# A one-launch attention and expert kernel: its attention phase in another order over five engines

## The chip, the cores and the metric

One core of a Trainium2 chip runs the whole program. The metric is the device time of one execution in microseconds (us). The kernel before took 904.66 us (median of 3 runs, 904.51 to 906.7).

## The reference

The input is 128 rows of 128 tokens. A token's position is its distance to the last separator in its row plus 2, or 1 behind a padding token, so that only 129 rows of the table can ever occur. The program makes use of that.

```python
h = table[positions(x)]                       # (128, 128, 256)
h = h + attention(layernorm(h))               # 16 heads of 16, softmax over the 128 rows of x, per column
h = h + experts(layernorm(h))                 # top 6 of 8 gated experts, and a shared one
```

In attention the sequence runs over the 128 rows of x, column by column. For column b the scores depend only on which of the 129 positions stand there. So the kernel computes the exponentials of 129 x 129 scores per head once (ET), counts how often each position occurs in each column (`count`), and gets the softmax's sum and its weighted values for column b as products of ET with the counts and with the values scaled by the counts.

## The kernel before, in words

All work is written out by hand per engine; five instruction streams are tied by semaphores, and the order in a stream is the order of its code.

**First stage.** SyncE (SP) loads the table, x, and the weights, then issues one DMA of 8.4 MB that fills the row buffer `rows_dram` (line 440). GpSimd sets constants. TensorE runs filling products on zeros (`fill`, line 478), transposes the normalised table, makes Q and K (line 502) in four quads, scores (511), the counts of columns 0 to 55 out of one-hot tiles (528), the small values `v_small` (536), the full values (539), the transposes of the exponentials (`turn`, 545), the query of position 129 (555) and its value (557), and sums for the small columns (576). ScalarE copies Q and K out, makes the exponentials (877) and copies transposed parts (882 to 895); VectorE makes positions, one-hots (1075), maxima (1087) and adds biases.

**Small groups.** Column b can only have positions up to b + 2, so columns go in groups of 8. Groups 0 to 6 (G1 = 7) have at most 64 positions and use half the array (line 605). For each group, values are scaled by the counts of its 8 columns: four copies on ScalarE (`cv_small_part`, 891) and four on GpSimd (1419), in two buffers. TensorE makes 16 products into PSUM (605). VectorE normalises (1133), makes the next inverse (1116) and, behind groups 0 to 3, two one-hots each for the groups 7 to 14 (`hots`, 1081); GpSimd makes group 15's (1390). TensorE then transposes the group before (`small_transposes`, 590), and ScalarE copies that to `ctxT` (913). Behind group 4 TensorE counts all late columns (627, 72 one-column products) and VectorE copies the counts. The key of position 129 is turned in behind group 1 (611, 613). Then come the sums `den` (634).

**Large groups.** Groups 7 to 15 work the same way with the full array, in four slots q of four heads: products (779), a transposition step of the group before (647), VectorE's normalisation (1229) and inverse (1210), ScalarE's five copies scaled by counts (`cv_part`, 921) and GpSimd's three (1429), and ScalarE's four copies to `ctxT` (`columns_out`, 971). Beside that the expert weights are split in a high part (ScalarE, `weights_high`, 941 to 949) and a low part (VectorE, `weights_low`, with its places in `LOWS`; two pieces on GpSimd, 1434). `specials` (1147) prepares position 129 for group 15.

**Chunks.** 22 chunks of 384 rows follow: projection, norm, router, ten blocks of gate and up products (three matmuls each), the down products. Per block ScalarE makes silu and `hid_hi` (1007), VectorE the product (1305), GpSimd `hid_lo` (1468) and the row fetches of a later chunk (`fetch_rows`, 1398 and 1400). The first chunk is written as its own case.

The lines that say the order of the small groups on ScalarE:

```python
for g in range(G1):
    if g + 2 < G1:
        cv_small_part(g + 2)
    ...
    small_columns_out(g)
```

## Time and profile before

| | |
|---|---|
| median of 3 runs | 904.66 us |
| profiled execution | 907.06 us |
| its span | 905.3 us |
| mean granted TensorE clock | 0.992 |
| TensorE busy | 884.4 us (98%) |
| VectorE, GpSimd, ScalarE busy | 704.0, 544.4, 323.9 us |

The profile is of one execution, whose own time is longer than its span, the time between its first and last instruction. PE is TensorE, DVE is VectorE, ACT is ScalarE, POOL is GpSimd. Busy time is summed; "idle before <-releaser" is how long an engine had nothing running before that instruction and whose semaphore came last. The granted clock is given as a share of 2.4 GHz.

### The profile page before, as it was taken

To read this page: it belongs to the slowest core of one execution; us is meant where nothing else is said; L and a number is where in the kernel's file an instruction comes from. 1 tells how busy PE (TensorE), PEld (TensorE's weight loads), DVE (VectorE), ACT (ScalarE), POOL (GpSimd) and SP (SyncE) were. 2 spreads that over 40 slices of the span, in tenths; PEclk is the share of its full clock that TensorE was granted. 3 is DMA by queue.
4 is the path that set the end of the run, shared out by engine and by line. 5 is a ranking of instruction groups with operands and counts; after the bars stand their busy time and mean duration, and the time that the engine had idled before them with its cause. 6 is when DMAs were issued, how large, how long until landed. Compare 5 with 4: busy or idle time off the path is not lost.

```text
span 905.3 us, 17970 instructions
## 1 busy us (share of the span) xinstructions
PE 884.4 (98%) x6367; PEld 853.9 (94%) x6367; DVE 704.0 (78%) x1733; ACT 323.9 (36%) x720; POOL 544.4 (60%) x580
## 2 busy tenths in 40 slices
PE   7798999999999999999999999999999999999998
PEld 5698989999999999999999999999999999999998
DVE  4847777878878878778788788788787787887875
ACT  3548533233233332332333333333333323323232
POOL 5844653666666566566566666665665665666643
PEclk9989999999999999999999999999999999999999
DMA  8900010121221221222212212212212122122122
GB/s 321 357 2 1 18 31 7 47 81 47 83 76 47 83 71 53 84 54 69 88 38 81 81 46 82 75 51 82 71 54 82 42 83 82 43 82 77 47 70 72
DMA packets 33277, 66.96 MB, mean 74 GB/s; under 512 B 4706, under 2 KB 23652, under 8 KB 32804
## 3 DMA queue, kind: packets, MB, share of 16 engines
q1 hardware_dynamic: 23300, 39.77, 11.8%
q0 software_dynamic: 9312, 25.44, 10.8%
q8 instruction: 52, 0.85, 0.4%
q10 hardware_dynamic: 576, 0.59, 0.2%
q14 instruction: 37, 0.30, 0.1%
HBM read 31.96 MB, written 33.82 MB: 73 GB/s over the span
## 4 chain that ended last, share of the span: by engine, by line
PE 94%; ACT 3%; DVE 1%; issue 1%; POOL 0%; DMA 0%; SPq 0%; DVEq 0%; POOLq 0%
PE psum L660 28%; PE psum L662 27%; PE psum L661 27%; PE psum L779 2%; PE psum L692 2%; PE psum L647 1%; ACT region L921 1%; PE psum L590 1%; PE psum L605 1%; PE psum L702 1%; PE psum L704 1%; PE psum L502 1%; PE psum L627 1%; PE psum L634 0%; ACT wgu_hi L949 0%
## 5 line engine op out<-in xcount | busy, mean ns | idle before, releaser
L1468 POOL TENSOR_TENSOR hid_lo<-region,hid_hi 128x384 fp32r<-128x384 f32 x220 | 223.7, 1017 | 242.8 <-ACT hid_hi L1007 242.1
L660 PE MATMUL psum<-xT_hi,wgu_hi 128*128 128x384 f32 x880 | 296.0, 336 | 0.0
L661 PE MATMUL psum<-xT_lo,wgu_hi 128*128 128x384 f32 x880 | 295.6, 336 | 0.0
L662 PE MATMUL psum<-xT_hi,wgu_lo 128*128 128x384 f32 x880 | 295.5, 336 | 0.0
L1007 ACT ACTIVATE hid_hi<-region 128x384 fp32r<-128x384 f32 x220 | 115.7, 526 | 411.4 <-DVE region L1305 399.6
L660 PE MATMUL psum<-wdn_hi,hid_hi 128*128 128x256 f32 x660 | 192.6, 292 | 2.0 <-POOL hid_lo L1468 1.4
L662 PE MATMUL psum<-wdn_hi,hid_lo 128*128 128x256 f32 x660 | 186.0, 282 | 0.0
L661 PE MATMUL psum<-wdn_lo,hid_hi 128*128 128x256 f32 x660 | 185.8, 281 | 0.0
L660 PEld LDWEIGHTS psum<-xT_hi,wgu_hi 128*128 128x128 f32 x880 | 165.9, 188 | 0.3 <-ACT ctxT L971 0.3
L661 PEld LDWEIGHTS psum<-xT_lo,wgu_hi 128*128 128x128 f32 x880 | 165.9, 188 | 0.0
L662 PEld LDWEIGHTS psum<-xT_hi,wgu_lo 128*128 128x128 f32 x880 | 165.2, 188 | 0.0
L1305 DVE TENSOR_TENSOR region<-psum,region 128x384 f32<-128x384 f32 x220 | 121.8, 554 | 38.2 <-PE psum L662 35.2
L1002 ACT ACTIVATE region<-psum 128x384 f32<-128x384 f32 x220 | 107.4, 488 | 107.5 <-PE psum L662 107.5
L1460 POOL DMA_INDIRECT region<-compact_rows,out_idx x125 | 122.4, 979 | 33.4 <-POOL out_idx L1456 16.5
L1317 DVE SCALAR_TENSOR_TENSOR region<-psum,small,region 128x256 f32<-128x256 f32 x264 | 125.5, 475 | 20.5 <-PE psum L662 18.5
L1319 DVE SCALAR_TENSOR_TENSOR region<-psum,small,region 128x256 f32<-128x256 f32 x264 | 127.8, 484 | 9.4
L660 PEld LDWEIGHTS psum<-wdn_hi,hid_hi 128*128 128x128 f32 x660 | 124.4, 189 | 10.2 <-issue 8.5
L661 PEld LDWEIGHTS psum<-wdn_lo,hid_hi 128*128 128x128 f32 x660 | 125.0, 189 | 0.0
L662 PEld LDWEIGHTS psum<-wdn_hi,hid_lo 128*128 128x128 f32 x660 | 124.8, 189 | 0.0
L1400 POOL DMA_INDIRECT region<-biased_rows,table_idx x66 | 66.3, 1005 | 24.5 <-POOL table_idx L1398 17.4
L1202 DVE TENSOR_TENSOR xT_lo<-psum,xT_hi 128x256 fp32r<-128x256 f32 x66 | 27.8, 424 | 54.5 <-ACT xT_hi L990 54.3
L1429 POOL TENSOR_SCALAR region<-vals 128x256 f32<-128x256 f32 x27 | 26.8, 1008 | 24.7 <-PE psum L779 21.1
(190 smaller groups left out, 1052.8 us busy)
## 6 DMA issues: line engine op xcount, KB each, us to landing
out<-region SPq DMA_DIRECT2D x20, 768.0 KB, 3.3
compact_rows<-keep SPq DMA_DIRECT2D x1, 8448.0 KB, 34.4
compact_rows<-region SPq DMA_DIRECT2D x21, 256.0 KB, 2.1
ctxT<-in_w_ffn SPq DMA_DIRECT2D x3, 1280.0 KB, 11.8
compact_rows<-region SPq DMA_DIRECT2D x21, 128.0 KB, 1.7
region<-compact_rows,out_idx POOLq DMA_INDIRECT x125, 3.3
region<-biased_rows,table_idx POOLq DMA_INDIRECT x66, 2.8
region<-in_w_qk SPq DMA_DIRECT2D x2, 512.0 KB, 8.4
```

What stands on the lines that cost most here:

```text
L660: mm(o, lhs[0], rhs[0], start=start, stop=False)
L661: mm(o, lhs[0], rhs[1], start=False, stop=False)
L662: return mm(o, lhs[1], rhs[0], start=False, stop=stop)
L1002: A(sg[:, j % 2, :], bank[2 * (j % 2)][:, 0:C], ACT.Silu).then_inc(silu_done, 1)
L1007: A(hid_hi[:, (10 * par + j) % 4, :], hid[:, j % 2, :], ACT.Copy).then_inc(hhi_done, 1)
L1202: V.tensor_tensor(xT_lo[:, par, :, cols], front_bank(c, par, 3 + t)[:, 0:D].rearrange("p (k n) -> p k n", k=K), xT_hi[:, par, :, cols].bit ...
L1305: V.tensor_tensor(hid[:, j % 2, :], bank[2 * (j % 2) + 1][:, 0:C], sg[:, j % 2, :], ALU.mult).then_inc(hid_done, 1)
L1317: V.scalar_tensor_tensor(a, b[:, 0:D], w[:, 2 * p:2 * p + 1], a, ALU.mult, ALU.add).then_inc(acc_half, 1)
L1319: V.scalar_tensor_tensor(a, b[:, D:2 * D], w[:, 2 * p + 1:2 * p + 2], a, ALU.mult, ALU.add).then_inc(acc_done, 1)
L1400: G.indirect_dma_start(out=(emb_first if first_chunk(c) else emb[:, par])[:, t, :], out_offset=None, in_=biased_dram[:, :], in_offset=bass ...
L1460: G.indirect_dma_start(out=gath[:, par, i, :], out_offset=None, in_=rows_dram[:, :], in_offset=bass.IndirectOffsetOnAxis(ap=out_idx[:, par ...
L1468: G.tensor_tensor(hid_lo[:, slot, :], hid[:, j % 2, :], hid_hi[:, slot, :].bitcast(F32), ALU.subtract).then_inc(hlo_done, 1)
```

## The change

- The filling products ahead of the first transposes are 18 instead of 8 and 3. The row buffer's fill waits for the expert weights. `iota` is loaded by a DMA of its own to another place.
- TensorE's first stage: early counts stand between Q/K and scores, in three portions; the full values product goes behind group 0, the last position's value behind group 1, its query ahead of the transposes, the last key behind group 2. The early sums use banks 6 and 7.
- Two copies of transposed exponentials go from ScalarE to VectorE. Group 0's first four scaled values are one product on VectorE.
- Small groups 1 to 6: six scaled copies on ScalarE and two on GpSimd. One-hots go behind groups 0 to 5 as `HOT_AFTER` says, late counts behind groups 2 to 6 as `COUNT_AFTER` says, and the counts are copied in two parts.
- Large groups: a generator `columns_out` gives ScalarE's stream back after each column copy, and two scaled copies are made there; the weight pieces, the table load of Silu, the first `ctx_high`, the low parts and `specials` get other places. GpSimd takes four low pieces and the `pick_at` operations.
- First chunk: the router's softmax stands behind the first hidden product, and the row fetches behind blocks 2 to 4.

```diff
 HOT_POOL = [NG - 1]
+HOT_AFTER = {0: (7, 8), 1: (9,), 2: (10,), 3: (11, 12), 4: (13,), 5: (14,)}
+COUNT_AFTER = {2: (7, 8), 3: (9, 10), 4: (11, 12), 5: (13,), 6: (14, 15)}
...
+            for i in range(2):
+                sp.wait_ge(ld_gu[i], 16)
             sp.dma_start(rows_dram.rearrange("(p r) d -> p r d", p=P),
...
             pe.wait_ge(ones_set, 1)
-            fill(8, bank[3])
...
-            fill(3, bank[3])
...
+            queries_keys(0)
+            queries_keys(1)
+            queries_keys(2)
+            scores(0)
+            queries_keys(3)
+            pe.wait_ge(score_exp, 1)
+            for i in range(3):
+                early_counts(i)
             pe.wait_ge(ld_wv, 16)
             pe.wait_ge(score_exp, 2)
             for r in range(2):
                 for k in range(K):
-                    mm(bank[1][HW * r:HW * (r + 1), 0:P], xnT[:, k, 0:HW],
...
-                last = mm(bank[1][:, D:2 * D], xnT[:, k, 0:P], w_v_sb[:, k, :], start=(k == 0), stop=(k == K - 1))
-            last.then_inc(v_ps, 1)
...
+            for i in range(3, G1 - 1):
+                early_counts(i)
...
+                last = mm(bank[0][0:H, HW:HW + NPOS], Qd[:, g, :], kT[:, g, 0:NPOS], start=(g == 0), stop=(g == QUADS - 1))
+            last.then_inc(q129_ps, 1)
+            early_counts(G1 - 1)
+
+            def values():
+                for k in range(K):
+                    last = mm(bank[1][:, D:2 * D], xnT[:, k, 0:P], w_v_sb[:, k, :], start=(k == 0), stop=(k == K - 1))
+                last.then_inc(v_ps, 1)
...
+            def last_value():
+                pe.wait_ge(v_sb, 1)
+                for k in range(K):
+                    last = mm(bank[1][0:H, D:2 * D], xnT[:, k, P:P + 1].to_broadcast([P, H]), w_v_sb[:, k, :],
...
+                w = hot_width(i)
+                for b in range(GB * i, GB * (i + 1)):
+                    last = mm(bank[1][0:w, b:b + 1], onehot(i)[:, b - GB * i, :], ones_bf, start=True, stop=True)
+                if i == NG - 1:
+                    last = mm(bank[1][0:H, 256:257], is129.to_broadcast([P, H]), ones_bf, start=True, stop=True)
+                if i in (G1 + 1, NG - 1):
...
-
...
-                mm(bank[0][0:H, HW:HW + NPOS], Qd[:, g, :], kT[:, g, 0:NPOS], start=(g == 0), stop=(g == QUADS - 1))
-            for k in range(K):
-                last = mm(bank[0][0:H, D:2 * D], xnT[:, k, P:P + 1].to_broadcast([P, H]), w_v_sb[:, k, :],
-                          start=(k == 0), stop=(k == K - 1))
-            last.then_inc(q129_ps, 1)
...
-            pe.wait_ge(et_dve, 2)
-            pe.wait_ge(et_act, 4)
+            pe.wait_ge(et_dve, 4)
+            pe.wait_ge(et_act, 2)
+            pe.wait_ge(count2_sb, 1)
...
+                        last = mm(bank[6 + r][HW * s:HW * (s + 1), i * NE:(i + 1) * NE], small_heads(r, s, i),
...
-                pe.wait_ge(cvs_act, g + 1)
                 pe.wait_ge(cvs_pool, g + 1)
+                if g == 0:
+                    pe.wait_ge(cvs_dve, 1)
+                else:
+                    pe.wait_ge(cvs_act, g)
...
+                if g == 0:
+                    values()
                 if g == 1:
-                    pe.wait_ge(v_small_sb, 2)
-                    pe.wait_ge(v_sb, 1)
-                    nc.tensor.transpose(bank[1][0:H, 0:P], Es[:, :, P], ident).then_inc(etk_ps, 1)
-                    pe.wait_ge(q129_exp, 1)
-                    nc.tensor.transpose(bank[1][:, P:P + H], E129[:, 0:P], ident[0:H, 0:H]).then_inc(etk_ps, 1)
+                    last_value()
+                if g == 2:
+                    last_key()
+                    pe.wait_ge(vb_sb, 1)
+                    mm(bank[1][:, NE:NB], zero_bf.to_broadcast([P, P]), zero_bf.to_broadcast([P, NB - NE]), start=True, stop=True)
+                if g == G1 - 1:
+                    for i in COUNT_AFTER[g]:
+                        late_counts(i)
...
-            pe.wait_ge(count_sb, 2)
+                if g == 3:
+                    pe.wait_ge(count_sb, 1)
+                if g < G1 - 1:
+                    for i in COUNT_AFTER.get(g, ()):
+                        late_counts(i)
+
+            pe.wait_ge(count_sb, 3)
             pe.wait_ge(etk_sb, 2)
...
+            pe.wait_ge(count_sb, 4)
...
-            act.dma_start(cst, consts[:, C_KEEP:C_ALL]).then_inc(ld_cst, 16)
...
             act.dma_start(keep[:, :], consts[:, 0:C_KEEP]).then_inc(ld_keep, 16)
...
+                queries_keys_out(g)
+            exponentials(0)
+            exponentials(1)
+            queries_keys_out(3)
+            for i in range(2, 8):
+                exponentials(i)
+
             for i in range(2):
                 act.wait_ge(et_ps, 4 + i)
...
-                for i in range(4):
+                for i in range(6):
                     last = A(cv_small[:, g % 2, i, :], v_small, ACT.Copy, scale=count[:, GB * g + i:GB * g + i + 1])
...
-            act.wait_ge(et_ps, 6)
-            A(ET_last[:, :, 2:4, :], bank[7].rearrange("p (j h q) -> p j h q", j=2, h=2), ACT.Copy).then_inc(et_act, 1)
+            act.wait_ge(den1_ps, 4)
+            for r in range(2):
+                A(den_small[:, 4 * r:4 * r + 4, :].rearrange("p h b -> p (h b)"), bank[6 + r][:, 0:4 * NE], ACT.Copy).then_inc(den1_sb, 1)
             act.wait_ge(count2_sb, 1)
             act.wait_ge(v_small_sb, 2)
             act.wait_ge(q129_ps, 1)
-            cv_small_part(0)
-            act.wait_ge(den1_ps, 4)
-            for r in range(2):
-                A(den_small[:, 4 * r:4 * r + 4, :].rearrange("p h b -> p (h b)"), bank[2 + r][:, 0:4 * NE], ACT.Copy).then_inc(den1_sb, 1)
-            act.wait_ge(q129_max, 1)
-            act.wait_ge(vb_sb, 1)
-            A(E129, bank[0][0:H, HW:HW + NPOS], ACT.Exp, bias=qmax).then_inc(q129_exp, 1)
             cv_small_part(1)
...
             for g in range(G1):
                 if g + 2 < G1:
                     cv_small_part(g + 2)
-                if g == 0:
+                if g == 1:
+                    act.wait_ge(q129_max, 1)
+                    A(E129, bank[0][0:H, HW:HW + NPOS], ACT.Exp, bias=qmax).then_inc(q129_exp, 1)
+                if g == 2:
                     act.wait_ge(etk_ps, 2)
-                    A(ETk, bank[1][0:H, 0:P], ACT.Copy).then_inc(etk_sb, 1)
-                    A(ET129[:, :], bank[1][:, P:P + H], ACT.Copy).then_inc(etk_sb, 1)
-                small_columns_out(g)
+                    A(ETk, bank[0][0:H, 0:P], ACT.Copy).then_inc(etk_sb, 1)
+                    A(ET129[:, :], bank[0][:, P:P + H], ACT.Copy).then_inc(etk_sb, 1)
                 if g == G1 - 2:
-                    act.wait_ge(count_sb, 2)
-                    act.wait_ge(v_sb, 1)
-                    cv_part(G1)
+                    act.wait_ge(count_sb, 1)
+                    act.wait_ge(vb_sb, 1)
+                    cv_part(G1, 0, 5)
+                if g < G1 - 1:
+                    small_columns_out(g)
...
-                elif i == 1:
+                elif i < 3:
                     act.wait_ge(ld_dn, 16)
-                    A(wdn_hi[:, :], raw_dn, ACT.Copy).then_inc(split_act, 1)
+                    n = FB * D // 2
+                    A(wdn_hi[:, n * (i - 1):n * i], raw_dn[:, n * (i - 1):n * i], ACT.Copy).then_inc(split_act, 1)
...
+            cv_part(G1 + 1, 0, 5)
             weights_high(0)
+            weights_high(1)
+            small_columns_out(G1 - 1)
+            weights_high(2)
             for g in range(G1, NG - 1):
-                if g + 2 < NG and g > G1 - 1:
-                    cv_part(g + 2)
-                for i in {7: (1,), 8: (2,), 9: (3,), 10: (4,), 11: (5,)}.get(g, ()):
-                    weights_high(i)
-                columns_out(g)
-                if g == G1 + 1:
+                slot = 0
+                for _ in columns_out(g):
+                    if g + 2 < NG and slot < 3:
+                        cv_part(g + 2, 2 * slot, min(5, 2 * slot + 2))
+                    if slot == 2 and g < G1 + 4:
+                        weights_high(3 + g - G1)
+                    slot += 1
+                if g == NG - 4:
                     A(warm, ident[:, 0:1], ACT.Silu)
-                if g == EARLY:
+                if g == EARLY + 2:
                     act.wait_ge(trs_out, len(SMALL))
                     ctx_high(0)
...
             dve.wait_ge(hot_zero, 1)
-            for i in range(G1):
+            dve.wait_ge(ld_hot, 16)
+
+            def early_hots(i):
...
+            for i in range(5):
+                early_hots(i)
             for i in range(4):
                 score_maxima(i)
+            early_hots(5)
...
-            dve.wait_ge(count2_ps, 2)
-            V.tensor_copy(count[:, 0:NE], bank[0][:, 0:NE]).then_inc(count2_sb, 1)
+            early_hots(6)
             for i in range(6, 8):
...
+            dve.wait_ge(count2_ps, 2)
+            V.tensor_copy(count[:, 0:NE], bank[0][:, 0:NE]).then_inc(count2_sb, 1)
...
-            V.tensor_tensor(v, bank[1][:, D:2 * D], b_v_sb, ALU.add).then_inc(v_sb, 1)
+            ET_last = ET[:, 8:16, :].rearrange("p (j h) q -> p j h q", j=2)
+            dve.wait_ge(et_ps, 3)
+            V.tensor_copy(ET_last[:, :, 0:2, :], bank[4].rearrange("p (j h q) -> p j h q", j=2, h=2)).then_inc(et_dve, 1)
+            dve.wait_ge(count2_sb, 1)
+            dve.wait_ge(v_small_sb, 2)
+            V.tensor_tensor(cv_small[:, 0, 0:4, :], v_small.unsqueeze(1).to_broadcast([P, 4, P]),
+                            count[:, 0:4].unsqueeze(2).to_broadcast([P, 4, P]), ALU.mult).then_inc(cvs_dve, 1)
+            dve.wait_ge(et_ps, 6)
+            V.tensor_copy(ET_last[:, :, 2:4, :], bank[7].rearrange("p (j h q) -> p j h q", j=2, h=2)).then_inc(et_dve, 1)
             dve.wait_ge(q129_ps, 1)
             V.tensor_reduce(qmax, bank[0][0:H, HW:HW + NPOS], axis=AX.X, op=ALU.max, negate=True).then_inc(q129_max, 1)
-            V.tensor_tensor(cVb, bank[0][0:H, D:2 * D], b_v_sb[0:H, :], ALU.add).then_inc(vb_sb, 1)
...
-                if g == 5:
-                    dve.wait_ge(count_ps, 1)
...
-                if g < 4:
-                    for i in HOT_DVE[2 * g:2 * g + 2]:
-                        hots(i)
-                if g == 4:
-                    for i, (b, T) in enumerate(PICKS):
-                        V.tensor_scalar(pick_at[:, i:i + 1], pos[:, b:b + 1], float(OFFSET[b] - T * P), None, ALU.add)
+                if g == 3:
+                    dve.wait_ge(count_ps, 1)
+                    V.tensor_copy(count[:, NE:NM], bank[1][:, NE:NM]).then_inc(count_sb, 1)
+                for i in HOT_AFTER.get(g, ()):
+                    hots(i)
+                if g == 0:
+                    dve.wait_ge(v_ps, 1)
+                    V.tensor_tensor(v, bank[1][:, D:2 * D], b_v_sb, ALU.add).then_inc(v_sb, 1)
+                if g == 1:
+                    dve.wait_ge(vb_ps, 1)
+                    V.tensor_tensor(cVb, bank[1][0:H, D:2 * D], b_v_sb[0:H, :], ALU.add).then_inc(vb_sb, 1)
+            dve.wait_ge(count_ps, 2)
+            V.tensor_copy(count[:, NM:NB], bank[1][:, NM:NB]).then_inc(count_sb, 1)
+            V.tensor_copy(c129, bank[1][0:H, 256:257]).then_inc(count_sb, 1)
+            dve.wait_ge(count_sb, 3)
+            V.tensor_scalar(dcount, keep[0:H, C_ID:C_ID + H], c129, None, ALU.mult).then_inc(count_sb, 1)
...
-            LOWS = {(7, 3): (0,), (8, 2): (1,), (8, 3): (2,), (9, 2): (3,), (9, 3): (4,), (10, 2): (5,), (10, 3): (6,),
-                    (11, 2): (7,), (11, 3): (8,), (12, 0): (9,), (12, 2): (10,), (12, 3): (11, 12)}
+            LOWS = {(7, 1): (0,), (8, 0): (1,), (8, 2): (2,), (8, 3): (3,), (9, 0): (4,), (9, 2): (5,), (9, 3): (6,),
+                    (10, 2): (7,), (10, 3): (8,), (11, 2): (9,), (11, 3): (10,)}
...
-                    if q == 1 and g < NG - 1:
+                    if g < NG - 1 and q == (0 if g == NG - 2 else 1):
                         sums_inverse(g + 1)
                     for i in LOWS.get((g, q), ()):
                         weights_low(i)
-                    if g == NG - 3 and q == 2:
+                    if g == G1 and q == 0:
                         specials()
...
                     if p == 0:
+                        softmax_turn(c, par)
+                    if p == 0 and not first:
                         softmax_in(c, par)
                     hidden(c, 2 * p)
+                    if first and p == 0:
+                        softmax_in(c, par)
...
+            for i, (b, T) in enumerate(PICKS):
+                last = G.tensor_scalar(pick_at[:, i:i + 1], pos[:, b:b + 1], float(OFFSET[b] - T * P), None, ALU.add)
+            last.then_inc(picks_set, 1)
...
-            pool.wait_ge(q129_ps, 1)
             for g in range(G1):
+                if g == 1:
+                    pool.wait_ge(q129_ps, 1)
                 after(pool, us_ps, 4 * (g - 1))
-                for i in range(4, GB):
+                for i in range(6 if g else 4, GB):
                     last = G.tensor_scalar(cv_small[:, g % 2, i, :], v_small, count[:, GB * g + i:GB * g + i + 1], None, ALU.mult)
...
+            pool.wait_ge(vb_sb, 1)
...
-                if g in (12, 13):
-                    at = PIECE * (g - 9)
-                    pool.wait_ge(split_act, 5)
-                    G.tensor_tensor(wgu_lo[:, at:at + PIECE], raw_gu[0][:, at:at + PIECE], wgu_hi[:, at:at + PIECE].bitcast(F32),
+                if 10 <= g < 14:
+                    part_of, at = (g - 10) // 2, PIECE * (3 + g % 2)
+                    to = part_of * HALF + at
+                    pool.wait_ge(split_act, 6 + 2 * part_of)
+                    G.tensor_tensor(wgu_lo[:, to:to + PIECE], raw_gu[part_of][:, at:at + PIECE], wgu_hi[:, to:to + PIECE].bitcast(F32),
                                     ALU.subtract).then_inc(split_pool, 1)
...
-                        if j < CT:
-                            rows(j)
+                        if j in range(2 * first, 2 * first + CT):
+                            rows(j - 2 * first)
```

## Rows read from the trace of the kernel before

**Rows 1.** windows, core 0: time and, per engine, busy us (instructions); granted clock; DMA.
```profile
28.77:58.68 29.91, 25.43 (x382) 22.56 (x383) 19.41 (x38) 13.24 (x43) 24.38 (x28) 0.83 0.55 192
58.68:123.12 64.44, 58.70 (x489) 54.51 (x488) 46.77 (x82) 43.43 (x92) 32.82 (x33) 1.00 0.04 11
...
132.53:905.30 772.77, 769.32 (x5180) 752.76 (x5178) 616.44 (x1556) 252.40 (x544) 465.76 (x487) 1.00 0.21 65
```

**Rows 2.** windows, TensorE alone: busy us (instructions), granted clock, DMA share, GB/s.
```profile
19.00:22.40 3.40, 3.40 (x23) 0.51 0.98 372
...
42.80:53.10 10.30, 10.30 (x133) 0.50 0.12 39
```

**Rows 3.** timeline, TensorE: start, length, instructions, idle time before and its releaser.
```profile
16.49 0.75 PE L511 MATMUL psum<-region 32*128 32x129 f32 x16 [0.72 <-ACT region L869]
...
37.34 1.10 PE L605 MATMUL psum<-region 64*64 64x128 f32 x32 [1.37 <-issue]
...
41.35 1.10 PE L605 MATMUL psum<-region 64*64 64x128 f32 x32 [1.89 <-ACT region L891]
...
43.83 4.86 PE L627 MATMUL psum<-small,ctxT 128*66 128x1 bf16 x72
...
48.73 1.98 PE L605 MATMUL psum<-region 64*64 64x128 f32 x32
```

**Rows 4.** chain of work that ended last, up to 27 us: start, length, what.
```profile
8.84 1.39 PE psum L482 x3
10.23 3.77 PE psum L502 x24
...
17.24 1.89 PE psum L528 x112
...
20.11 2.00 PE psum L539 x4
...
24.16 0.86 PE psum L557 x4
25.02 1.92 PE psum L545 x16
```

**Rows 5.** line 1419, GpSimd's products for the small groups: ns min/median/max.
```profile
L1419 POOL TENSOR_SCALAR region<-region,vals x28: 597/602/2610, 25.2 to 47.3; 128x128 f32<-128x128 f32 x28
```

**Rows 6.** groups by line in the small groups: count, busy us, mean ns, idle before.
```profile
L1081 DVE TENSOR_TENSOR ctxT<-region 128x528 bf16<-128x528 f32 (+7 forms) x8 | 6.9, 909 | 0.0
L1116 DVE RECIPROCAL region<-region 128x64 f32<-128x64 f32 x7 | 3.8, 544 | 3.6 <-ACT region L902 3.6
...
L891 ACT ACTIVATE region<-region,vals 128x128 f32<-128x128 f32 x24 | 7.5, 389 | 0.0
```

**Rows 7.** windows of large groups 10 (with a wait) and 13 (without), all engines.
```profile
76.09:83.19 7.10, 5.51 (x51) 5.35 (x49) 5.02 (x8) 6.12 (x12) 3.12 (x3) 1.00 0.00 0
...
95.61:100.93 5.32, 5.32 (x50) 5.32 (x49) 5.26 (x9) 3.69 (x9) 5.27 (x5) 1.00 0.01 3
```

**Rows 8.** groups by line, 64.2 to 100.9: count, busy us, mean ns, idle before.
```profile
L1229 DVE TENSOR_TENSOR region<-psum,region 128x512 f32<-128x512 f32 x23 | 15.7, 684 | 6.8 <-PE psum L779 6.5
...
L971 ACT ACTIVATE ctxT<-psum 128x462 f32<-128x462 f32 (+10 forms) x23 | 9.3, 432 | 5.8 <-PE psum L647 5.7
L1210 DVE RECIPROCAL region<-psum 128x128 f32<-128x128 f32 x6 | 5.7, 948 | 0.0
...
L949 ACT ACTIVATE wgu_hi<-ctxT 128x1280 fp32r<-128x1280 f32 x4 | 5.0, 1258 | 0.0
L1165 DVE TENSOR_TENSOR wdn_lo<-ctxT,wdn_hi 128x640 fp32r<-128x640 f32 x4 | 3.3, 816 | 0.0
```

**Rows 9.** chain of work that ended last, in the first chunk.
```profile
128.40 0.31 POOL table_idx L1398
...
129.48 1.09 POOL region L1400
```

**Rows 10.** timeline, TensorE, in the first chunk.
```profile
131.74 0.36 PE L660 MATMUL psum<-wdn_hi,hid_hi 128*128 128x256 f32 x1 [1.39 <-POOL hid_lo L1468]
```

141 lines of the change are left out of this document (69 added, 72 removed).

## The prediction, made before the changed kernel was run

> **What bounds the kernel now.** I read the sums by stage first. TensorE is busy 769 of the 773 us behind 132.5, and the diff leaves every matmul of that stretch as it is. What can change lies ahead of it, above all 29.9 us of small groups at a mean clock of 0.83 and 64.4 us of large groups up to the first chunk, 5.7 us of them without work for TensorE [rows 1]. Then the clock: it is granted at half (1.2 GHz) from 19.0 to 22.4 and from 42.8 to 53.1 [rows 2]. What TensorE did before the second fall is bursts of 1.1 us with gaps of 1.4 and 1.9 us between them [rows 3]. Ahead of about 12 us the page prints 1.00, but three filling products of 512 columns took 1.39 us, 0.46 each, which is 1.2 GHz too, and the first Q/K products follow at it [rows 4].
>
> Then what each stage waits for. In the small groups GpSimd is the limit: its products take 0.60 us, but some up to 2.61, where they lie beside VectorE's one-hots (0.91 on average) [rows 5, 6], so that TensorE starts a group 4.0 us after the last one; and behind group 4 all 72 late counting products stand in one block of 4.86 us at half clock [rows 3]. In the large groups a group without a wait takes 5.3 us of TensorE, but one takes 7.1, with ScalarE busy 6.1 of it and TensorE idle 1.6: column copies of 0.43 stand there behind a weight copy of 1.26 and five products [rows 7, 8]. In the first chunk TensorE stands idle for 1.39 us until hid_lo of block 1 is done, which is queued on GpSimd behind the row fetch [rows 9, 10].
>
> The profiled execution took 907.06 us, span 905.3 and 1.8 around it. The median is 904.66, so the profiled one lies 2.4 above it and a little over the highest of the three (906.7).
>
> **Part A, up to the first small group, which starts 28.77 now** [rows 3, 4, 6]. The longer fill is 18 products at up to 0.46 us: from 0.9 to 9.2 at most. If the clock rises on the way it ends before the transposes of the table can start; otherwise it delays them by up to 1.6 us, which is hidden up to about 10, where the Q/K products start now. I expect these at full clock: 24 took 3.77, and I put the first 2 us at half, as the fills ahead of them: -1.1. The full values product (2.00) goes behind group 0, the last position's (0.86) behind group 1: -2.9. The early counts (1.89) move into the time in which TensorE waits for ScalarE's last Q/K copies (0.72 now): -0.7. VectorE takes over two PSUM copies of ET and group 0's four copies as one 128x512 product, three operations at some 0.7 (such a size takes 0.68 [rows 8]); only one of them lies behind the last transpose, where ScalarE had a copy and then four products of 0.39: -0.2. The sum is -4.9 at full clock. Now the clock also fell at 19.0, for 3.4 us; if it falls there again it meets the 24 transposes, 16 of which took 1.92 at full clock; 13 of them at half cost +1.6. There will be two more products ahead (small values, last query) than now, but the thin counts too, so the row of now is nearest, and I take the fall. **A = -3.3**, bounds -4.9 and -1 (a stretch at half over the Q/K products too).
>
> **Part B, small groups, 29.9 us now** [rows 1, 3, 5, 6]. GpSimd keeps two products per group, 0.6 plus one caught beside a one-hot, about 2.0. ScalarE makes six, 1.8 in sequence, and column copies of some 0.4: 2.3 to 2.6. VectorE has 1.2 for normalising, 0.5 for an inverse and mostly one one-hot: 2.6 to 3.7. TensorE has 1.1, transposes of 1.0 and counts of 0.3 to 0.6. So VectorE and the new waits set the pace. From the start of group 0 I get, at full clock, the starts of groups 1 to 6 at +2.7 (ScalarE's six products behind the den copies), +6.8, +11.4, +15.1, +17.8 and +20.2; now groups 3 to 5 start at +8.6, +12.6 and +20.0. Group 2 comes late since the last value's product waits for v, which VectorE makes behind a normalisation, an inverse and two one-hots (3.3 us from +1.4), and the transposes of group 0 and group 2 itself are queued behind that wait. In the same way group 3 is queued behind the last key, which waits for the exponential that ScalarE does after six products, and group 4 behind counts 9 and 10, which wait for VectorE's copy of the first counts. Then a group takes 2.4 to 2.7; counts 14 and 15 and the transposes of group 5 follow, den at +23.5 and the first large group at +27.5. **B = -2.4**; what is gained is mostly the block of counts at half clock. Bounds: -3.5 (each wait shorter by a third) and 0 (a stretch at half clock: a burst of products takes 1.98 instead of 1.10).
>
> **Part C, large groups** [rows 7, 8]. Per slot ScalarE now has a column copy and two products, and one weight copy behind the fifth product; the load of the Silu table and the early ctx copy leave the crowded groups. ScalarE has 5.2 per group, TensorE 5.3, and no column copy stands behind a whole series, so most of the 5.7 us goes. VectorE is late next: the pieces of low weights are packed earlier, three each in groups 8 and 9, 4 x 0.68 + 0.95 + 3 x 0.82 = 6.1, over TensorE's 5.3, and the special products (1.4, estimated from their widths) stand in group 7 between two normalisations. Slot by slot I get, from the start of group 7, group 10 at 17.6 (17.4 now), group 11 at 23.5 (24.5 now), then 5.3 each and group 14 at 39.6 (42.3 now); two short waits behind it, 0.7 together, go with the specials and the earlier inverse. **C = -3.4**, bounds -5.7 (all idle time) and 0. GpSimd's two more weight pieces lie beside its waits for TensorE; groups 12 and 13 could be late by 0.3.
>
> **Part D, first chunk** [rows 9, 10]. hid_lo of block 1 no longer waits for the index copy and the fetch (0.31, 1.09 and what lies between) and would be ready before TensorE has done its projection, so the whole 1.39 goes. The fetches follow from block 2 on, and their consumer is a chunk away; softmax_in behind the first hidden product costs nothing, as the weights are asked for later. **D = -1.4**, bounds -1.4 and 0.
>
> **Costed at nothing.** The fill of the row buffer waits for the weights; only SP waits there, behind it is queued only the first store, a chunk later, and were that cover gone the late start of the fill would count in full. The 64 KB of iota on ScalarE's queue, and the waits for it, are covered by the arithmetic of positions. The six pick_at operations go to GpSimd behind its one-hots, where it idles before the counts are there.
>
> **Sum.** -3.3 - 2.4 - 3.4 - 1.4 = -10.5. From the profiled execution 896.6, from the median 894.2. One trace can't say whether its 2.4 us over the median are time at half clock of which the change removes a part, so I put the time between: 895.2.
>
> **A rule against the trace.** The fall at 42.8 came though no wait of TensorE shown ahead of it was over 1.9 us [rows 2, 3]. By that row a fall in the new small groups is possible too, whose longest wait I put at 1.5 us. The Trainium skill (TensorE: Matmul & The Clock Gate, section "Why this matters for your kernels") lets the half rate come back only after longer gaps than these. By that rule no stretch at half clock would lie behind the fill, which is the first rival.
>
> **Rivals.**
> 1. No fall behind the fill: A at its full -4.9, and B's waits 0.6 shorter: 895.2 - 1.6 - 0.6 = 893.0. For it: TensorE's work is denser. Against: the two falls of now. Chance 0.2.
> 2. The large groups give nothing: VectorE, with 6.1 us in two groups and the specials in group 7, is waited for in ScalarE's place: 895.2 + 3.4 = 898.6. For it: group 10 comes no earlier above. Against: from group 10 on VectorE has 5.1. Chance 0.17.
> 3. The clock falls in the small groups and stays down for two of them, as from 42.8 now: 0.9 each for two bursts of products and two of transposes, so +3.5: 898.7. Chance 0.15.
> 4. Slower: the clock stays down for all small groups and the den products. Products and transposes of seven groups cost 14 x 0.9, values 2, counts 2.4, den 3.7, in all 20.7, of which 4 fit into waits: 895.2 + 16.7 = 911.9. It is slower than before by over 0.3% once some three quarters of the stretch are at half. For it: 10.3 us at half in one piece now. Against: the counts, 4.86 us of thin work in one block, are spread. Chance 0.03.
> 5. The moves only shift the waits: last value, last key and count copy each come 0.8 later than I have, and B is 0: 897.6. Chance 0.1.
> The forecast has 0.35.
>
> **Range and chances.** 891.5 to 899.5: below, rival 1 with 1.5 more in C; above, rivals 2 and 3 with 0.8 for an unlucky run. 0.3%, 2.7 us, is about what a measurement of this kernel can tell from no change. Only rival 4, and a sum of rivals 2, 3 and 5, are not faster by more: faster 0.93, same 0.04, slower 0.03.
>
> **What would show it.** Right: first small group near 25.4, first large group near 53; two GpSimd products per group; counts in pieces of 8 to 16; no wait of TensorE over 0.5 us on a column copy in groups 9 to 13, and groups 11 to 13 at 5.3 us each; block 1's hid_lo directly behind block 0's. Wrong: a granted clock of 0.5 over more than two groups, TensorE waiting for VectorE in groups 10 to 13, or steady chunks longer than now.

## The result, and the profile after

The changed kernel takes **896.47 us** (median of 4 runs, 895.83 to 897.07) against 905.1 for the kernel before, whose three runs above have a fourth beside them here: a ratio of 0.9902, with an interval of 0.9885 to 0.9919, or 8.6 us less. The forecast was 895.2 in a range of 891.5 to 899.5. The profiled execution took 896.86, its span is 895.0; before they were 907.06 and 905.3. The traces differ by 10.3 us of span and the medians by 8.6, since the profiled execution of before lay 2.0 us above its median and that of the changed kernel 0.4.

The page of the changed kernel, busy time first, then TensorE and its granted clock in 40 slices:

```profile
PE 879.0 (98%) x6374; PEld 850.6 (95%) x6374; DVE 702.2 (78%) x1729; ACT 325.6 (36%) x727; POOL 535.8 (60%) x576
...
PE   8799999999999999999999999999999999999998
...
PEclk9999999999999999999999999999999999999999
```

TensorE has 5.4 us less busy time than before (884.4) for slightly more products, because less of it is at half clock. The stages answer to [rows 1] and [rows 2]. They are, in order: the idle time ahead of the Q/K products, the products themselves, then small groups, large groups, and the rest from the first gate product on:

```profile
8.14:10.16 2.02, 0.22 (x3) 0.16 (x2) 1.95 (x8) 0.39 (x1) 0.94 (x2) 1.00 1.08 381
10.80:14.20 3.40, 3.40 (x18) 3.40 (x17) 0.73 (x2) 1.26 (x4) 3.40 (x6) 0.50 1.04 428
...
25.38:52.98 27.60, 23.16 (x403) 19.82 (x394) 19.86 (x35) 20.02 (x63) 12.29 (x16) 1.00 0.83 294
52.98:113.44 60.46, 58.16 (x489) 54.40 (x488) 44.76 (x80) 40.47 (x86) 35.32 (x35) 1.00 0.04 12
...
113.44:895.00 781.56, 777.12 (x5227) 761.12 (x5226) 623.03 (x1574) 255.64 (x551) 471.86 (x493) 1.00 0.21 65
```

The reader is to see five things. The first small group starts at 25.38 where it started at 28.77. The small groups take 27.60 where they took 29.91, all at full clock. The large groups take 60.46 where they took 64.44. From the first gate product to the end there is only 0.62 less (before, from 123.12 to 905.30, 782.18). And there is one stretch at half clock, 3.4 us long, but over the Q/K products, where I had expected full clock, and none over the transposes behind them, where I had expected it. The timeline of TensorE shows it, and the three waits in the small groups that the prediction named:

```profile
0.91 5.57 PE L489 MATMUL psum<-small 128*128 128x512 bf16 x18 [0.91 <-POOL small L1446]
...
10.16 4.57 PE L508 MATMUL psum<-region 128*128 128x130 f32 x24 [1.80 <-DMA region<-in_w_qk]
...
20.78 3.13 PE L587 MATMUL psum<-keep,ctxT 128*128 128x128 f32 x24
...
25.38 1.06 PE L640 MATMUL psum<-region 64*64 64x128 f32 x32
...
30.36 1.04 PE L562 MATMUL psum<-region 128*16 128x256 f32 x4 [1.07 <-DVE vals L1200]
...
34.75 0.28 PE L568 MATMUL psum<-keep,ctxT 128*16 128x128 f32 x1 [1.30 <-ACT special L963]
...
39.83 0.81 PE L578 MATMUL psum<-small,ctxT 128*82 128x1 bf16 x16 [1.01 <-DVE vals L1195]
40.57 1.10 PE L640 MATMUL psum<-region 64*64 64x128 f32 x32
...
43.34 1.10 PE L640 MATMUL psum<-region 64*64 64x128 f32 x32
```

L489 are the filling products; 40.57 and 43.34 are the starts of small groups 4 and 5.

In the large groups the waits on column copies that [rows 8] belonged to are gone, and a new one stands ahead of group 15. TensorE:

```profile
97.68 0.60 PE L680 MATMUL psum<-keep,region 128*128 128x128 f32 x4
99.23 1.13 PE L812 MATMUL psum<-region 128*128 128x128 f32 x8 [0.96 <-issue]
```

The page names nobody for these 0.96 us ("issue"). GpSimd's timeline does: its three products for group 15 (L1508) end at 99.13, and they stand behind ctx_lo, the index copy and three row fetches.

```profile
89.78 1.82 POOL L1486 TENSOR_TENSOR ctx_lo<-ctxT,ctx_hi 128x768 fp32r<-128x768 f32 x1
91.54 0.18 POOL L1473 COPY table_idx<-rows_sb 128x3 uint32<-128x3 uint32 x1
92.64 1.21 POOL L1475 DMA_INDIRECT ctxT<-biased_rows,table_idx  x1 [0.92 <-POOL table_idx L1473]
...
96.40 2.73 POOL L1508 TENSOR_SCALAR region<-vals 128x256 f32<-128x256 f32 x3
```

Against the steps of the prediction, by the traces: **A** -3.39 (forecast -3.3), **B** -2.31 (-2.4), **C** -3.98 (-3.4), **D** -0.62 to the end (-1.4). Up to TensorE's first down product D is larger: it starts 7.06 behind the first gate product where it started 8.62 behind it, which is 1.56 less. From that product to the end the changed kernel needs 774.50 us and the one before 773.56, so 0.94 is given back somewhere in the 22 chunks. TensorE's waits from 380 us on show where:

```profile
PE psum L693 <- DVE region L1387: 1.0, 3, 0.3
PE psum L693 <- issue: 0.6, 1, 0.6
```

The kernel before had one such wait of 0.33 on VectorE and one "issue" of 0.25.

### The profile page after: what moved, and what is told of

Read it like the earlier page. It is cut to its first block, busy times and chain, and to the rows that moved or that the text cites. A ratio compares the mean times of both kernels' runs of the same rounds, so it can differ in the third digit from the quotient of the medians.

```text
span 895.0 us, 17991 instructions
## 1 busy us (share of the span) xinstructions
PE 879.0 (98%) x6374; PEld 850.6 (95%) x6374; DVE 702.2 (78%) x1729; ACT 325.6 (36%) x727; POOL 535.8 (60%) x576
## 4 chain that ended last, share of the span: by engine, by line
PE 91%; DVE 2%; issue 0%; ACT 0%; DVEq 0%
PE psum L693 28%; PE psum L694 27%; PE psum L695 27%; PE psum L812 3%; PE psum L680 2%; PE psum L725 2%; PE psum L735 1%; PE psum L737 1%; DVE region L1348 1%; PE psum L795 0%; DVE region L1371 0%; PE psum L816 0%; DVE region L1387 0%; DVE region L1345 0%; DVE region L1350 0%
## 5 line engine op out<-in xcount | busy, mean ns | idle before, releaser
L1475 POOL DMA_INDIRECT region<-biased_rows,table_idx x66 | 66.3, 1004 | 24.5 <-POOL table_idx L1473 17.4
L1486 POOL TENSOR_TENSOR ctx_lo<-ctxT,ctx_hi 128x768 fp32r<-128x768 f32 x22 | 40.6, 1844 | 0.7 <-ACT ctx_hi L993 0.7
```

Source lines behind the costliest of these rows:

```text
L1475: G.indirect_dma_start(out=(emb_first if first_chunk(c) else emb[:, par])[:, t, :], out_offset=None, in_=biased_dram[:, :], in_offset=bass ...
L1486: G.tensor_tensor(ctx_lo[:, :, :], ctxT[:, :, bass.ds(c * C, C)], ctx_hi[:, :, :].bitcast(F32), ALU.subtract).then_inc(ctxlo_done, 1)
```

## The experiments

All twelve kernels are edits of the changed one, timed beside the kernel before. In each execution the mean granted clock is recorded too, and that turned out to matter: a 3.4 us stretch at half clock is 0.002 of it (1.7 of 895 us). The table sets the executions out by it; where the text says "at like clock", it compares within a column.

```
kernel            clock 1.000          0.998                          0.997 or less
before                                                                0.996: 904.4 to 905.0 (11)  0.991-0.992: 904.9 to 907.3 (22)
changed           895.83 896.07        896.86 897.07
e1 short fill                          896.73                         0.996: 897.03 897.12 897.38
e2 bridge         896.99 897.34        898.03 898.50                  0.996: 899.15  0.994: 899.68
e3 products 1st                        895.25 895.96 896.13 896.18
e4 fetch early    897.26               897.62 898.21 898.40 898.41
e5 four/four      895.49 895.69        896.35 897.20
e6 counts block   894.17               895.70 896.36 896.71           0.996: 897.00  0.992: 899.75
e7 columns last                        897.08 897.95                  0.996: 898.36 898.39 899.21
e8 waits moved    892.30 893.27 893.48 894.28                         0.994: 898.70  0.992: 900.22
e9 both           892.49 892.86        894.06 894.08                  0.992: 897.64 899.55
e10 e3 + e7       895.63               896.56 896.70                  0.996: 898.75 899.35 899.47
e11 old weights   897.26 897.62        898.10 899.25 899.65           0.996: 901.58
e12 fill at once  895.59 895.60        897.11 897.64                  0.996: 898.91
```

**1. The old fill.**

```
-            fill(18, bank[3])
+            fill(8, bank[3])
...
             last.then_inc(xnT_ps, 1)
+            fill(3, bank[3])
```

> The changed kernel with the old fill alone: 8 products ahead of the table's transposes and 3 behind them. My forecast gave the longer fill 1.1 us (Q/K at full clock), but in the changed kernel the Q/K products took 4.57 us and the clock was half from 10.8 to 14.2. Theory 1 (the 18 fills bring nothing that lasts): Q/K again 3.8 to 4.6 us, first small group at 25.4 +- 0.4, time within 0.7 us of the changed kernel (896.5). Rival (the fill is what keeps the second fall, over the transposes, away): a half-clock stretch near 19 to 22 comes back, the 24 transposes take 4.3 to 4.9 us instead of 3.13, first small group at 26.6 to 27.2, time about 898.

Measured: 897.08, so 0.6 more. The three fills behind the transposes took 1.46, half speed as in [rows 4], and Q/K 4.08; seven other kernels below, which have the long fill, show 2.92. So the long fill does what I had it do, where the clock doesn't fall right behind it. The first small group starts at 24.54, earlier than in the changed kernel (25.38) and than theory 1 had it (25.0 to 25.8): Q/K starts 0.33 earlier, at 9.83, and takes 0.49 less than the changed kernel's 4.57. Three of four executions have a mean clock of 0.996, which none of the changed kernel has: they hold one more stretch at half clock. In the profiled one a stretch lies at 36.1 to 39.6, in the small groups, and none over the transposes. Theory 1's time holds; its reason (the fill brings nothing that lasts) does not quite.

**2. A bridge of eight more filling products between the table's transposes and the Q/K products.**

```
             last.then_inc(xnT_ps, 1)
+            fill(8, bank[3])
```

> The changed kernel with 8 more filling products between the table's transposes and the Q/K products, where TensorE waits 1.80 us for the weights. Theory 1 (the pause from 6.5 to 10.2 is what brings the half clock on at 10.8): the 24 Q/K products take 2.6 to 3.0 us instead of 4.57, the first small group starts 1.2 to 1.8 us earlier (23.6 to 24.2), time 894.9 to 895.4. Rival (the clock falls once in this stretch anyway, after whatever dense work): the fall comes later, over the scores, counts or transposes, first small group at 25.2 or later, time 896.2 to 897. Second rival (VectorE's chain of maxima and copies binds, not TensorE): Q/K short, but first small group only 0.3 to 0.8 earlier.

Measured: 898.26, more than any of the theories had. TensorE's timeline:

```profile
10.00 2.85 PE L509 MATMUL psum<-region 128*128 128x130 f32 x24
...
17.57 1.80 PE L551 MATMUL psum<-region 128*16 128x129 f32 x8
...
21.39 0.16 PE L527 MATMUL psum<-small,ctxT 128*64 128x1 bf16 x1 [1.51 <-issue]
21.48 4.31 PE L588 MATMUL psum<-keep,ctxT 128*128 128x128 f32 x24
```

The Q/K products run at full clock, as theory 1 had it, though so do those of seven kernels without a bridge (part A below comes back to this). Then the clock falls at 17.7, in the middle of unbroken work, and stays down to 24.5: the last query takes 1.80 instead of 1.06 and the 24 transposes 4.31 instead of 3.13. The first small group starts at 27.08. That is the course that the prediction gave to the changed kernel in part A, and the rival of this run, only worse. A wait of 1.51 that no engine releases comes on top (the last section comes back to it), and even the two executions at clock 1.000 are 1.2 slower than the changed kernel's.

**3. GpSimd's products of group 15 ahead of the fetches.**

```
                 if g == NG - 2:
                     ctx_low(0)
+                if g == NG - 1:
                     pool.wait_ge(ld_rows, 16)
```

> The changed kernel with GpSimd's three products of group 15 ahead of the index copy and the three row fetches of the first chunk (the ctx_lo subtraction stays where it is). Theory 1 (TensorE's new wait of 0.96 us ahead of group 15 is GpSimd's products, queued behind the fetches): the wait goes, the first chunk's gate products start at 112.4 to 112.6 instead of 113.44, time 895.4 to 895.7. Rival (the rows, fetched 2.7 us later, are waited for by VectorE's residuals in their place): first gate product at 113.2 or later, a wait of VectorE's residual on a DMA of 0.5 to 2 us in the trace, time 896.2 to 897.5.

Measured: 896.04, and at like clock 895.25 to 896.18 against 896.86 and 897.07, so 1.1 less. The wait is gone, and the stretch from the first large group to the first gate product takes 59.28 instead of 60.46:

```profile
52.52:111.80 59.28, 57.93 (x490) 54.37 (x489) 44.76 (x80) 40.48 (x86) 35.31 (x35) 1.00 0.04 12
```

The later fetches cost VectorE 0.56 us of waiting for the first row, beside TensorE's work. Theory 1 holds for the wait, though its 895.4 to 895.7 is reached by one execution only. (The gate product itself came at 111.80, 1.64 earlier; the rest is that this execution reached its first small group at 24.02, at full clock over Q/K, and met its half-clock stretch at 35.3.)

**4. The first chunk's fetches where they were.**

```
-                        if j in range(2 * first, 2 * first + CT):
-                            rows(j - 2 * first)
+                        if j < CT:
+                            rows(j)
```

> The changed kernel with the row fetches of the first chunk back behind hid_lo of blocks 0 to 2, as before the change. Theory 1 (part D, -1.4, as forecast): TensorE waits some 1.2 to 1.6 us for hid_lo of block 1 again, time +0.9 to +1.5 over the changed kernel (897.4 to 898). Rival (of the 1.56 gained at the first down product 0.9 is given back later whatever is done here, since from the first gate product to the end the changed kernel needs 781.55 us against 782.14): time +0.4 to +0.7 (896.9 to 897.2), and the three short waits of TensorE on VectorE's add_experts, 1.0 together, are gone.

Measured: 898.21, at like clock 1.2 to 1.3 more. Theory 1 on the time, and not in its reason: hid_lo of block 1 was waited for 0.58 only, not 1.2 to 1.6. From the first gate product to the first down product this trace needs 7.80 where the changed kernel's needs 7.06, so 0.74 is what the fetches cost there. Another 0.58 between the two traces lies far ahead of them: the first small group starts at 25.96, behind a wait that the last section describes. VectorE's softmax_in stays behind the first hidden product here; that this takes the rest of the 1.39 away is argued, not shown. And the three short waits on VectorE of about 0.3 are there all the same, so what is given back does not come from part D: the rival falls.

**5. Four products on ScalarE and four on GpSimd.**

```
-                for i in range(6):
+                for i in range(4):
...
-                for i in range(6 if g else 4, GB):
+                for i in range(4, GB):
```

> The changed kernel with the small groups' products back at four on ScalarE and four on GpSimd. Theory 1 (GpSimd's four products were the pace of the small groups, as I read it from the trace of before): the groups behind group 3 come 3.0 to 4.0 us apart instead of 2.4 to 2.8, the first large group starts 2 to 4 us later than 52.98, time 898.3 to 900.2. Rival (VectorE's normalising and one-hots and TensorE's three waits, 3.4 us together, set the pace of the changed kernel, and GpSimd's two further products fit under them): first large group at 53 to 54, time 896 to 897.5.

Measured: 896.02; at clock 1.000 895.49 and 895.69 against 895.83 and 896.07. Nothing is lost, and the rival holds. First the stretch of the small groups by busy times, then GpSimd's products in it:

```profile
24.69:53.34 28.65, 24.49 (x403) 21.08 (x394) 19.90 (x35) 16.53 (x51) 21.11 (x27) 0.94 0.84 296
```

```profile
L1495 POOL TENSOR_SCALAR region<-region,vals 128x128 f32<-128x128 f32 x28 | 20.0, 734 | 6.7 <-PE psum L640 4.2 <-DVE vals L1158 2.5
```

The 28.65 hold a half-clock stretch from 39.7 to 43.1. GpSimd makes 28 products of 734 ns where the kernel before took 22.5 us for its 28, 822 ns each, and sits idle for TensorE 4.2 us besides. It is not the pace.

**6. The late counts in one block behind group 4, with one copy.**

```
-COUNT_AFTER = {2: (7, 8), 3: (9, 10), 4: (11, 12), 5: (13,), 6: (14, 15)}
+COUNT_AFTER = {4: (7, 8, 9, 10, 11, 12, 13, 14, 15)}
...
+                if g == 5:
+                    dve.wait_ge(count_ps, 2)
+                    V.tensor_copy(count[:, NE:NM], bank[1][:, NE:NM]).then_inc(count_sb, 1)
```

(and the other copies of the counts there too, the ones ahead of them gone, and the one-hots two per group behind groups 0 to 3)

> The changed kernel with all 72 late counting products and the 73rd of one column in one block behind small group 4, their one-hots two per group in groups 0 to 3, and one copy of the counts ahead of group 5's normalising, as before the change. Theory 1 (the block of thin products brings on the half clock and costs 4.9 us, as at 43.8 in the trace of before): a half-clock stretch over the block or right behind it, 24 more tenths of a microsecond in it than at full clock, first large group at 54.5 to 57, time 898.3 to 900. Rival (the block alone does not bring the clock down, and the wait of 1.0 us for the first copy of counts, which it doesn't need, pays for it): block of 2.4 to 2.6 us at full clock, first large group at 52.5 to 54, time 896 to 897.2.

Measured: 896.53, from 894.17 to 899.75, wider than the changed kernel's. At clock 1.000 the block is 1.7 to 1.9 *faster*, at 0.998 0.7 on average, since the wait for the first copy of counts is gone. Its profiled execution:

```profile
40.82 2.92 PE L578 MATMUL psum<-small,ctxT 128*66 128x1 bf16 x72
43.67 0.17 PE L580 MATMUL psum<-small 128*16 128x1 bf16 x1
43.77 1.98 PE L640 MATMUL psum<-region 64*64 64x128 f32 x32
```

The block takes 2.92, mostly at full clock, and the clock goes down at its end, from 43.5 to 46.9 (and once more, ahead of it, from 29.8). So the block by itself costs nothing here. Whether its spreading brings fewer stretches at half clock, six executions against four can't say: two of these six are at 0.996 or less and none of the changed kernel's, and the medians are the same.

**7. ScalarE's old order in the large groups.**

```
-                for _ in columns_out(g):
-                    if g + 2 < NG and slot < 3:
-                        cv_part(g + 2, 2 * slot, min(5, 2 * slot + 2))
...
+                if g + 2 < NG:
+                    cv_part(g + 2, 0, 5)
+                if g < G1 + 4:
+                    weights_high(3 + g - G1)
+                for _ in columns_out(g):
+                    pass
```

> The changed kernel with ScalarE's order in the large groups as before the change: five products, then the weight copy, then the column copies; everything else (weights halved and begun earlier, GpSimd's two more pieces, specials in group 7, the Silu table later) stays. Theory 1 (part C is the alternation of copies and products): groups of 6 to 7 us with TensorE waiting on column copies again, 0.5 to 1.0 us in each group that has a weight copy, first large to first chunk 62.5 to 64.5 us instead of 60.46, time 898.5 to 900.5. Rival (part C came from the work packed earlier and from ScalarE having less behind group 11): 60.4 to 61.5 us, time 896.4 to 897.5.

Measured: 60.44 us for the stretch, the rival's number, but 898.36 as a time, of which three executions had a clock of 0.996; the two at 0.998 are 0.5 over the changed kernel's on average. TensorE waits four times on a column copy, 1.1 us in all, and no longer ahead of group 15. So this run couldn't tell a worthless alternation from one whose worth is hidden by GpSimd's late products. Run 10 is the same edit with that cover taken away.

**8. The releasers of TensorE's three waits moved forward.**

```
                 if g == 0:
                     dve.wait_ge(v_ps, 1)
                     V.tensor_tensor(v, bank[1][:, D:2 * D], b_v_sb, ALU.add).then_inc(v_sb, 1)
+                for i in HOT_AFTER.get(g, ()):
+                    hots(i)
...
+                if g == 0:
+                    act.wait_ge(q129_max, 1)
+                    A(E129, bank[0][0:H, HW:HW + NPOS], ACT.Exp, bias=qmax).then_inc(q129_exp, 1)
                 if g + 2 < G1:
                     cv_small_part(g + 2)
```

(each is taken out of its old place, and the first copy of the counts stands ahead of group 3's normalising)

> The changed kernel with the releasers of TensorE's three waits in the small groups moved ahead of what they stand behind: v (values) ahead of the one-hots of groups 7 and 8, the exponential of the last query ahead of ScalarE's six products, the first copy of the counts ahead of group 3's normalising. Theory 1 (those waits of 1.07, 1.30 and 1.01 set the pace of the small groups, as the forecast had it for groups 2, 3 and 4): groups 2, 3 and 4 start 0.9, 2.0 and 2.5 to 3.0 us earlier, the first large group 1.5 to 2.5 earlier (50.5 to 51.5), time 894.2 to 895.2. Rival (VectorE, which is idle for only 2.8 us between its first and last normalising there, becomes the bound): the waits go, but are replaced by waits on normalised groups, and the first large group comes 0 to 1 us earlier, time 895.6 to 896.5.

Measured: 893.88, at clock 1.000 892.30 to 893.48, which is 2.9 less than the changed kernel. The same products follow without a wait in the timeline, and behind it stands the row of the whole stretch:

```profile
27.32 1.04 PE L562 MATMUL psum<-region 128*16 128x256 f32 x4
...
30.34 0.29 PE L568 MATMUL psum<-keep,ctxT 128*16 128x128 f32 x1
...
34.70 0.78 PE L578 MATMUL psum<-small,ctxT 128*82 128x1 bf16 x16
```

```profile
23.47:48.42 24.95, 23.23 (x403) 19.90 (x394) 19.62 (x35) 20.03 (x63) 13.53 (x16) 1.00 0.99 349
```

24.95 instead of 27.60: theory 1, and VectorE does not become the bound. But two of six executions, at mean clocks of 0.994 and 0.992, took 898.70 and 900.22, more than any of the changed kernel.

**9. Runs 3 and 8 together** (both edits, as they stand above).

> The three releasers moved in the small groups and GpSimd's products of group 15 ahead of the fetches, together, on top of the changed kernel. Theory 1 (the two gains lie in different stretches and add): compared at like clock, 2.9 (executions at a mean clock of 1.0: 892.3 to 893.5 against 895.8 to 896.1) plus 1.0 (at 0.998: 895.3 to 896.2 against 896.9 to 897.1), so 891.4 to 892.5 without a half-clock stretch and about 892 to 893.5 as a median. Rival (the earlier end of the small groups brings longer half-clock stretches, as in two of six executions with the releasers moved, 898.7 and 900.2 at mean clocks of 0.994 and 0.992): a median above 894 and a spread of over 5 us.

Measured: 894.07 (892.49 to 899.55), a ratio to before of 0.9883, interval 0.9861 to 0.9905. Both theories have a part of it: at clock 1.000 it is 3.3 under the changed kernel, at 0.998 2.9 under; and two of six executions fell to 0.992, so that the rival's median above 894 and spread over 5 us are met. The two gains did not add in full at like clock: 0.2 to 0.3 below run 8 instead of 1.0, though from the second large group to the first gate product the trace has 53.63 against run 8's 54.85. With two executions in a column I can't say whether that is chance. The profiled execution is one of the two at 0.992. TensorE, at the end of the small groups:

```profile
43.55 0.55 PE L578 MATMUL psum<-small,ctxT 128*128 128x1 bf16 x16 [0.63 <-DVE ctxT L1129]
44.03 0.17 PE L580 MATMUL psum<-small 128*16 128x1 bf16 x1
44.13 1.70 PE L624 MATMUL psum<-keep,region 128*128 128x128 f32 x8
45.62 6.94 PE L666 MATMUL psum<-vals,region 128*128 128x72 f32 x32
```

From 44.5 to 58.1 the clock is at half, and den's products take 6.94 us.

**10. The old ScalarE order without its cover** (edits of 3 and 7).

> ScalarE's old order in the large groups (five products, weight copy, then column copies) on top of the kernel whose products of group 15 stand ahead of the fetches. With the old order alone the stretch from the first large group to the first chunk took 60.44 us against 60.46, but TensorE's 1.0 us wait ahead of group 15 was gone there too. Theory 1 (that wait was the cover: the alternation is worth what the waits on column copies add, 1.1 us in the trace of the old order): the stretch takes 60.2 to 60.6 us against 59.28 with the products first and the alternation, time 896.4 to 897.2 against 896.04. Rival (the alternation is worth nothing even without the cover, as the copies' waits replace waits on VectorE): 59.2 to 59.7 us, time 895.7 to 896.3.

Measured: 60.46 against 59.28 in run 3, and 0.75 more at like clock (0.998). Theory 1 on the stretch (the median, 897.72, is over its 896.4 to 897.2): the alternation is worth 1.2 us in the trace, which GpSimd's late products hide in the changed kernel. The stretch by busy times, then TensorE's waits in it:

```profile
52.61:113.07 60.46, 58.24 (x490) 54.37 (x489) 45.05 (x80) 40.56 (x86) 34.79 (x35) 1.00 0.04 12
```

```profile
PE psum L680 <- ACT ctxT L1010: 1.1, 4, 0.4
PE psum L812 <- DVE region L1291: 0.9, 1, 0.9
```

**11. The weights on their old schedule.**

```
-                    if slot == 2 and g < G1 + 4:
-                        weights_high(3 + g - G1)
+                    if slot == 2:
+                        for i in {7: (1, 2), 8: (3,), 9: (4,), 10: (5,), 11: (6,)}.get(g, ()):
+                            weights_high(i)
...
+            LOWS = {(7, 3): (0,), (8, 2): (1,), (8, 3): (2,), (9, 2): (3,), (9, 3): (4,), (10, 2): (5,), (10, 3): (6,),
+                    (11, 2): (7,), (11, 3): (8,), (12, 0): (9,), (12, 2): (10,), (12, 3): (11, 12)}
```

(with GpSimd at two pieces again)

> The changed kernel with the weights' copies and low parts on the schedule of before: all of the down weights copied in group 7, the first low part behind group 7's last normalising and the last ones in group 12, 13 pieces on VectorE and two on GpSimd; the alternation of copies and products, the later Silu table, the earlier specials stay. Theory 1 (what is left of part C: the weights' schedule brought the 4 us, since the alternation showed none of it): first large group to first chunk 62.5 to 64.5 us instead of 60.46, mostly in groups 11 and 12, time 898.4 to 900.4. Rival (part C came from the rest: the specials out of group 13, the inverse, the Silu table and the ctx copy later): 60.4 to 61.3 us, time 896.3 to 897.3.

Measured: 898.68, at like clock 1.5 to 2.0 more. The large groups take 63.46, 3.0 more than the changed kernel's; what follows takes 780.60, 0.96 less. Both stretches, then TensorE's waits in the large groups:

```profile
53.74:117.20 63.46, 58.39 (x489) 54.47 (x488) 48.00 (x82) 40.80 (x86) 32.63 (x33) 1.00 0.04 11
117.20:897.80 780.60, 777.24 (x5227) 760.70 (x5226) 622.27 (x1574) 255.64 (x551) 471.89 (x493) 1.00 0.21 65
```

```profile
PE psum L680 <- DVE region L1291: 3.1, 2, 1.6
PE psum L812 <- DVE region L1291: 1.4, 1, 1.4
```

Theory 1, with one turn: the waits are on VectorE's normalising, 4.5 us, not on copies. And this is the run that shows where the 0.94 of the chunks is given back. Its waits of TensorE from 380 us on are 0.3 on VectorE and 0.3 "issue", as before the change. From its first down product, at 124.26, it needs 773.54 us, where the kernel before needs 773.56 and the changed one 774.50.

**12. The row buffer's fill at once.**

```
             sp.wait_ge(ld_keep, 16)
-            for i in range(2):
-                sp.wait_ge(ld_gu[i], 16)
```

> The changed kernel without SyncE's wait for the gate and up weights ahead of the 8.4 MB fill of the row buffer. I costed that wait at nothing. Theory 1 (only the fill's start moves, and nobody near waits for it): time within 0.7 us of 896.47, no new wait of TensorE, ScalarE or VectorE on a DMA. Rival (the fill, queued with the weights while the DMA engines are fully busy up to 20 us, delays the weights and TensorE's instructions): the wait of TensorE at its 9th transpose, 0.9 in most traces, grows or a wait on the values' or feed-forward weights appears, time +0.7 to +3.

Measured: 897.11, at like clock 0.4 less and 0.4 more. Theory 1: SyncE's wait costs nothing that these runs can tell, as the prediction had it. TensorE's wait behind its seventh transpose is 1.22 here, the longest of the ten kernels that have it at this place (0.68 to 1.14 in the others), so that a part of the rival is not excluded.

## Why the prediction came out as it did

The time is right, to 1.3 us, and so are the sign and the order of size of each part. The reasons behind the parts are right for fewer of them.

**Part A** was right in size, by luck, and wrong in its course. The values' and last position's products and the early counts moved as read. The clock did otherwise: the changed kernel met its half-clock stretch over the Q/K products (4.57 us instead of the full-clock number) and not over the transposes. The step that failed is which products the fall meets. By the stages, the Q/K products start 0.05 later than before and take 0.68 more where I had 1.1 less, and everything behind them takes 4.12 less where I had 2.2 less, the 1.6 for the transposes among it: two misses of about 1.8 and 1.9 that cancel. The 1.1 was too much besides: at full clock the 24 products take 2.92 and not 2.7.

With the same 18 filling products they took 2.92 us in seven of the eleven profiled kernels that share that code and about 4.5 in the other four, the transposes met half clock in none of them, and the first small group started anywhere from 23.47 to 26.32. What I had forecast for A was one draw of several, and near the middle. Which draw it is can be read ahead of the Q/K products. Run 5 has:

```profile
0.91 6.36 PE L489 MATMUL psum<-small 128*128 128x512 bf16 x18 [0.91 <-POOL small L1446]
...
10.38 2.92 PE L508 MATMUL psum<-region 128*128 128x130 f32 x24 [1.96 <-DMA region<-in_w_qk]
```

The 18 fills took 5.55 to 5.69 us in the four traces with Q/K at half clock (the changed kernel and runs 4, 7 and 12) and 5.86 to 7.01 in the seven others, though the instructions are the same: the clock rose earlier in the four. From the fills' end to the Q/K products they then have 3.17 to 3.82 us, with 0.86 of work in it, against 1.82 to 3.11 in the seven. Run 2 has such a short fill too (5.62), but its bridge behind it, and full clock over Q/K.

**Part B** was right in size, -2.31 against -2.4, and in the course of the changed kernel; the reason for the gain is not borne out. Groups 1 to 6 start 2.81, 6.97, 11.31, 15.19, 17.96 and 20.39 behind group 0 and the first large group 27.60, each within 0.2 of what I had. The three waits that I had read out of the order of the instructions, on v, on the last query's exponential and on the first copy of the counts, were there with 1.07, 1.30 and 1.01 us; run 8 takes them away, and 2.65 us with them. They set the pace.

The reason was that GpSimd's four products held the groups back, and that what is gained is mostly the block of counts at half clock. The two traces do say where the gain lies: group 4 starts 15.19 behind group 0 where it was 12.58 [rows 3], so up to there the changed kernel is 2.61 slower; from group 4 to group 5 it needs 2.77 instead of 7.38, and there the kernel before has its block and its long stretch at half clock. But with the block back in one piece (run 6) or with GpSimd's four products (run 5) nothing is lost at like clock. In the kernel before GpSimd does make them almost without a pause from 30.1 to 47.9, idle for TensorE's groups only 0.2 us,

```profile
L1419 POOL TENSOR_SCALAR region<-region,vals 128x128 f32<-128x128 f32 x28 | 22.5, 822 | 9.4 <-PE psum L557 9.2 <-PE psum L605 0.2
```

beside two one-hots of VectorE per group; run 5 gives it back the products, but not all of these neighbours. So a part of B's 2.3 us may be the clock of one execution and not the change. An estimate: with the code of the changed kernel the small groups took 27.60 without a stretch at half clock and 28.22 to 29.22 in the five traces with one of 3.4 us (runs 1, 3, 10, 11 and 12), and the kernel before had 10.2 us of it in its 29.91. At that price it would need 25 to 28 at full clock. Against so high a price, its executions at 0.996 and at 0.992, 6.8 us more at half clock, differ by only 0.8 in their medians. No trace shows it without these stretches, and no run undoes both edits, each of which may cover for the other: what B is worth at like clock stays open.

**Part C** was larger than forecast, -3.98, and would be -5.16 without GpSimd's late products (run 3). Right: the five products and weight copies ahead of column copies were a cost, and the specials in group 7 and three low parts each in groups 8 and 9 did no harm. The step that failed is the one with VectorE late in groups 8 and 9 and group 10 at no gain: group 10 starts 16.67 behind group 7, where I had 17.6 and it was 17.52 (76.20 less 58.68), and group 11 at 22.01 where I had 23.5. Groups 8 and 9, which I had at VectorE's 6.1 each, took 5.47 and 5.57. I had priced the alternation and took the early packing for its cost; by runs 10 and 11 the schedule of the weights brings 3.0 and the alternation 1.2. I also missed that the 0.7 of short waits behind group 14 would be replaced: GpSimd's queue for group 15, ctx_lo, index copy and three fetches, is 6.6 us long, and its products come 1 us late. In the prediction GpSimd's two more weight pieces were laid beside its waits for TensorE, and its queue for group 15 was not followed.

**Part D** was right where I looked, 1.56 up to the first down product against 1.4, of which run 4's trace gives 0.74 to the fetches, and wrong as a sum to the end. The prediction took everything behind 132.5 for unchanged. It is not: 0.94 is given back in three waits on VectorE and one "issue". Run 4, with the old fetches, has them too, and so have all kernels with the new weights' schedule; run 11 and the kernel before have not. GpSimd's last weight piece ends at 87.1, more than 300 us ahead of the first of these waits, at 405.20. What it leaves behind is two instructions less on VectorE and two more on GpSimd. That this moves an instruction load of VectorE, or its place beside GpSimd's work, is argued, not shown.

**Rivals.** The first was no fall behind the fill, at 893.0. Executions of the changed kernel without any fall exist, but they took 895.83 and 896.07: a stretch costs 1.0 there and I had priced it at 2.2, and the executions with one, 896.86 and 897.07, were 1.8 over the forecast already. A rule of the Trainium skill (TensorE: Matmul & The Clock Gate, section "Why this matters for your kernels") stood beside it: half rate comes back only after longer gaps than the waits that the forecast had there. The fall at 10.8 agrees in kind, as TensorE worked only 0.86 of the 3.68 us between the fill's end at 6.48 and the Q/K products, and run 2, which fills most of that time, has no fall there. The later falls speak against the rule: in run 2 the clock fell behind nine microseconds without a wait, and in run 9 behind fourteen in which TensorE never waited more than 0.63. The second rival, VectorE bound in the large groups, is excluded by the group starts. The third and fourth, stretches over the small groups, did not happen in the changed kernel's profiled execution; they did in runs 1, 3, 5, 6, 9, 10, 11 and 12. The fifth, B at nothing, is excluded by the two traces as they stand, but not at like clock, as said; and run 8 shows that the moves did shift waits.

## What to carry to other kernels

Follow every queue through the stretch that you change, not only the engine that looks slow: the three waits that set the pace here, and the one that hid 1.2 us of gain, were all a product's releaser queued behind work that nobody needed yet, and each could be read from the order of the instructions. An edit undone with no effect is not worthless while another wait of the same length stands behind it; take the cover away and undo it again. And list each execution's granted clock beside its time: a kernel with less waiting (runs 8 and 9, 893.88 and 894.07) was faster than the changed kernel at like clock, and yet some of its executions lost more to half clock than any of the changed kernel's.

## What the runs showed that I had not expected

**The clock falls without a gap.** In run 9 it fell at 44.5 behind 14.0 us of which TensorE was busy 13.0, and stayed at half for 13.6 us in which it was busy throughout. In all the traces but run 8's, which has no fall, the clock falls between 10 and 45 us, is back by 58.2, and does not fall again while TensorE has work. What went ahead is not one thing: of the sixteen falls four lie over the Q/K products behind a pause, four behind waits of 1.0 to 1.9 us in the small groups, and eight beside or within 0.5 us behind one-column counting products, as in runs 6 and 9. Whether these products have a part in it, no run here separates. The stages up to there are also those in which the weights and the 8.4 MB fill keep the DMA engines busy up to some 47 us, at a share of 1.0 to 1.1 but for a gap (0.32 from 20 to 22 us and 0.13 from 22 to 24 in the changed kernel). That both belong together is a guess; no run here takes the fill away, and in run 9 the clock stays at half until 58.1 while the share is 0.24 from 47 us on and 0.00 from 50.

**A wait at a fixed place of the instruction stream.** TensorE stands for 0.68 to 1.22 us, with "issue" as the only reason, behind the 7th of its 24 transposes (L587) in every one of runs 3 to 12, and for 1.51 in run 2, eight products earlier, where eight more stand ahead of it. In the changed kernel's own trace and in run 1, which has seven products fewer there, it is missing. It goes with the place in the stream, not with the work. The records of the DMA queues say what it waits for. Queue 8 is one of those of kind "instruction"; its first packet behind the start, of 16 KB, takes 0.88 to 0.99 us, and in all eleven traces with the wait it has ended 1.40 to 1.61 us before TensorE goes on (run 3: from 18.04 to 18.98, the wait ends at 20.54). The changed kernel's trace reaches its transposes when run 4's does (20.78 and 20.79), but its packet ends at 20.44 and run 4's at 21.05, and only run 4 waits. That makes a load of instructions the likely reason; what sets the time of that load, no run shows.

**VectorE beside GpSimd.** In each chunk one VectorE product of 128x192 takes three to five times what its neighbours of the same size take:

```profile
400.77 0.35 DVE L1346 TENSOR_TENSOR region<-region 128x192 f32<-128x192 f32 x1
401.16 1.82 DVE L1348 TENSOR_TENSOR region<-region 128x192 f32<-128x192 f32 x1
```

Its 22 cases take 1051 to 1825 ns (before the change, that at 412.47 took 1.43), and the one shown lies beside a hid_lo of GpSimd that runs from 401.74 to 402.76. The Trainium skill (SBUF — State Buffer, section "SBUF: two separate sides") has the two share a port pair that one of them holds for a whole instruction while the other is blocked; that agrees in kind. That L1348 is slow in all 22 chunks, whatever lies beside it, these runs don't explain.
